# Relative attention on one core: every fourth copy of the placed offset scores on VectorE, and the sums over offsets cut in sixteen

## The chip, the cores and the metric

The program runs on one core of one Trainium2 chip. The core has TensorE (PE in the profile; PEld is its weight load), VectorE (DVE), ScalarE (ACT), GpSimd (POOL) and SyncE (SP, which here only issues DMAs). Each engine works through its own list of instructions in order, and the engines meet at semaphores. The metric is the device time of one execution in microseconds (us); lower is better.

## The reference, cut to what matters

The program computes two transformer layers: causal attention, a ternary feed-forward, a second attention with relative positions, and a routed expert feed-forward. The change is in the second attention alone:

```python
B, S, E, H, d = 16, 256, 256, 16, 16
qh, kh, vh = heads(q @ Wq.T + bq), heads(k @ Wk.T + bk), heads(v @ Wv.T + bv)   # (B, H, S, d)
qk = einsum('bhqd,bhkd->bhqk', qh, kh)
r_k = rel_emb(rk_table)                     # (S, S, d), by the offset k - q, clipped to 128
q_rk = einsum('bhqd,qkd->bhqk', qh, r_k)
attn = softmax((qk + q_rk) / sqrt(d))
w1 = einsum('bhqk,bhkd->bhqd', attn, vh)
r_v = rel_emb(rv_table)
w2 = einsum('bhqk,qkd->bhqd', attn, r_v)
out = (w1 + w2).reshape(B, S, E) @ Wo.T + bo
```

## The kernel before, in words

`relative_attention` takes four batch elements with their 16 heads at a time (64 rows, `BH`) and a quarter of the queries (64, `CQ`). That makes 16 portions of work, and each passes through a front and a back. `step(h)` does the front of portion h+1 and the back of portion h at once; h runs from -1 to 16, and I call it turn h. Turns 0 to 14 have both a front and a back. The scores of a portion are `score`, 128 keys by 2 key halves by 64 rows by 64 queries, in two buffers that take turns.

A turn has three stretches, written out by hand in each engine's list.

First stretch, sixteen slots (`for c in range(CH)`). The front places the offset scores q_rk of eight queries a slot: eight matmuls into one of two PSUM banks `ps_s` (line 1515), and ACT copies the bank into `score` (line 1386, semaphore `place_copied`). PE may place slot c when the copy of slot c-2 is done. In every second slot the back spreads the row maxima of four rows over the partitions (PE, line 1526), DVE subtracts them from the scores (`take_shift`, line 1275), and ACT takes the exponential (`take_exp`, line 1373). So ACT's list reads: two copies, one exponential, two copies, and so on.

Second stretch, sixteen slots. The front multiplies keys and queries (PE, line 1546) and DVE adds the product onto the placed scores (line 1296). The back weighs the values: 16 small matmuls a slot (line 1568) into the banks `ps_b`, and ACT copies the sums out (line 1406).

Third stretch, eight slots (`for c in range(MC)`). The front finds the row maxima: DVE takes the larger of the two key halves (`take_key_max`, line 1306), PE transposes it (line 1583), DVE reduces it (line 1313); after the eighth reduction PE turns the row maxima (lines 1602 and 1603) and DVE makes the shift of them (lines 1316 and 1318). The back computes w2: for each query a matmul of the scores with the rows of rv for that offset (line 1595), two of the sixteen pieces n behind each transposition. When a half of the pieces is done (`w2_done`), ACT copies it out (line 1412, `w2_copied`).

After the second of these copies SP issues 16 DMAs that move `w2_raw` to its places in `w2` (line 1114), POOL adds it to the sums of the values (line 1165, `av_added`), and in the next turn the tail of the portion follows (lines 1486 to 1498: two transpositions, the output product). Behind the 16 DMAs SP's list has, in order: the last part of the keys when a new group of four batch elements begins (line 1059, only behind turns 2, 6 and 10), the residual rows (line 1092), the queries of the portion after next (line 1049), and the rows of the batch elements to be projected next (lines 1029 and 1030).

Turns 0, 1, 4, 5, 8 and 9 carry the projections of the next group besides (`project`, in the slots of the first stretch and the beginning of the second): PE transposes and multiplies, ACT and DVE split the results in three bf16 parts, DVE normalises the rows (lines 1209 to 1218). The tail stands in the first stretch for turns whose h % 4 is 0 or 1, and in the second for the others. In turns 2, 6 and 10 the keys of the next group are loaded beside the third stretch: the first DMA of 1536 KB waits until all scores of the group are done.

Of the kernel before, what the change touches and what calls it, by code (L numbers as in the profile page):

```python
# [11 lines left out]
ACT = mybir.ActivationFunctionType  # L12
AX = mybir.AxisListType

P = 128
B, S, D = 16, 256, 256
# [839 lines left out]
def relative_attention(nc, x2, ctx, g_xattn, w_q, b_q, w_k, b_k, w_v, b_v, w_o, b_o, rk_t, rv_table, x3, pack, rv_ext):  # L856
# [31 lines left out]
    with ExitStack() as stack:  # L888
# [60 lines left out]

        placed, place_copied, scored, added = sem("placed"), sem("place_copied"), sem("scored"), sem("added")  # L950
        key_maxed, turned, maxed, max_turned, shift_ready = (sem(n) for n in ("key_maxed", "turned", "maxed", "max_turned", "shift_ready"))
# [14 lines left out]
        def fill_at(c):  # L966
            if c < CH:
                return c - 2 if c >= 2 else None
            return CH - 2 + (c - CH) // 2 if c % 2 == 0 and c < CH + 8 else None

        NORM_1 = 9

# [203 lines left out]
        def _(dve):  # L1177
# [69 lines left out]
            def step(h, front, back, tail, project_next):  # L1247
# [28 lines left out]

                for c in range(CH):
                    if back and c and c % 2 == 0:
                        take_shift(c // 2 - 1)
                    if tail and late == 0:  # L1280
                        take_tail(c)
                    if project_next and c >= 2:
                        project(u, fill_at(c))
                if back:
                    take_shift(MC - 1)
                for c in range(CH):
                    if project_next and fill_at(CH + c) is not None:
                        project(u, fill_at(CH + c))
                    if front:

                        k, h0 = c // 8, 4 * (c % 8)
                        if c % 8 == 0:
                            dve.wait_ge(place_copied, START + CH * (h + 1) + 8 + c)
                        dve.wait_ge(scored, START + CH * (h + 1) + c + 1)
                        part = by_query[1 - par][:, k, h0:h0 + 4]
                        dve.tensor_tensor(part, ps_s[c % 2][:].rearrange("p (c e q) -> p c q e", c=4, e=2), part, ALU.add).then_inc(added, 1)  # L1296
                    if tail and late == 1:
                        take_tail(c)
# [25 lines left out]
        def _(act):  # L1324
# [36 lines left out]
            def step(h, front, back, tail, project_next):  # L1361
# [17 lines left out]
                for c in range(CH):  # L1379
                    if front:  # L1380

                        act.wait_ge(placed, START + CH * (h + 1) + c + 1)
                        if c == 0 and back:
                            act.wait_ge(w2_done, START + 2 * h)
                        q0 = 8 * (c % 8)
                        act.activation(by_query[1 - par][:, c // 8, :, q0:q0 + 8, :],  # L1386
                                       ps_s[c % 2][:].rearrange("p (q c e) -> p c q e", c=HC, e=2), ACT.Copy).then_inc(place_copied, 1)
                    if back and c % 2 and c > 1:
# [29 lines left out]
        def _(pe):  # L1418
# [49 lines left out]
            def step(h, front, back, tail, project_next):  # L1468
# [33 lines left out]
                for c in range(CH):  # L1502
                    if front:
# [6 lines left out]
                        if c >= 2:  # L1510
                            pe.wait_ge(place_copied, START + CH * (h + 1) + c - 1)
                        for n in range(8):
# [21 lines left out]
                for c in range(CH):  # L1534
                    if project_next and fill_at(CH + c) is not None:
                        project(u, fill_at(CH + c))
                    if front:
# [3 lines left out]
                        if c < 2:  # L1541
                            pe.wait_ge(place_copied, START + CH * (h + 1) + 15 + c)
                        else:
                            pe.wait_ge(added, START + CH * (h + 1) + c - 1)
# [6 lines left out]
                    if back:  # L1551
# [20 lines left out]
                        if g % 8 == 7:  # L1572
                            ins.then_inc(av_done, 1)
                for c in range(MC):
                    if front:

                        if c == 0 and back:
                            pe.wait_ge(shifted, START + MC * h + MC)
                        if c >= 2:
                            pe.wait_ge(maxed, START + MC * (h + 1) + c - 1)  # L1580
                        pe.wait_ge(key_maxed, START + MC * (h + 1) + c + 1)
                        for n in range(4):
                            ins = pe.transpose(ps_t[c % 2][:, n * P:(n + 1) * P], key_max[c % 2][:, n * P:(n + 1) * P], ident[:])  # L1583
                        ins.then_inc(turned, 1)
                    if back:

                        if c % 4 == 0:
                            pe.wait_ge(av_copied, START + 2 * h + c // 4 + 1)
                        for n in range(2 * c, 2 * c + 2):
                            for k in range(NT):  # L1590
                                for j in range(4):
                                    q = NQ * j + n
                                    m = k * P + S - 1 - (back_first + q)
                                    out = ps_b[n // 8][32 * j:32 * j + 32, n % 8 * BH:(n % 8 + 1) * BH]
                                    ins = pe.matmul(out, rv[:, m * DH:m * DH + 32], by_query[par][:, k, :, q, :],  # L1595
                                                    start=(k == 0), stop=(k == NT - 1), skip_group_check=True,
                                                    tile_position=(0, 32 * j))
                        if c % 4 == 3:
                            ins.then_inc(w2_done, 1)
                if front:  # L1600
# [640 lines left out]
```

## Time and profile before

| | us |
|---|---|
| median of 3 runs | 2335.96 (2333.14 to 2336.88) |
| the profiled execution | 2330.6 |
| its span in the trace | 2328.8 |
| relative attention in it | about 617 to 1650 |
| PE busy, share of the span | 1753.9, 75% |
| DVE busy | 1224.7, 53% |
| ACT busy | 820.3, 35% |
| POOL busy | 656.4, 28% |

A row of the timeline gives the start in us from the span's start, the time that the merged instructions took, the engine (SPq is a DMA issue of SP), the line, what is written and read, and the count; in brackets the idle time of the engine before it and what ended that.
### The profile page before, as it was taken

The page shows a single profiled execution, that of the slowest core. Times are in us where ns is not written, and L with a number is a line of the kernel's source. Part 1 is how long each engine was busy: PE and PEld are TensorE (multiplying, and loading weights), DVE is VectorE, ACT ScalarE, POOL GpSimd, SP SyncE. Part 2 cuts the span into 40 slices and gives each one's busy share as a digit, 9 for nine tenths or more (in the row PEclk, how much of TensorE's full clock was granted, in tenths as well). Part 3 has the DMA queues.
Part 4 walks back from the last instruction along what each step waited for, and adds up shares of the span by engine and source line. Part 5 has one row for each costly group of instructions (what it writes and reads, how often), then busy time and mean ns, then how long its engine had stood idle before and what let it go on. Part 6 is the DMA issues. An engine that isn't in the chain of part 4 may idle for free. (4 is left out here: it accounts for less than half of the span.)

```text
span 2328.8 us, 52779 instructions
## 1 busy us (share of the span) xinstructions
PE 1753.9 (75%) x22307; PEld 1339.5 (58%) x22308; DVE 1224.7 (53%) x2352; ACT 820.3 (35%) x1484; POOL 656.4 (28%) x594
## 2 busy tenths in 40 slices
PE   5999998289564888888889887796567566676665
PEld 3777776178443666666667665674345354454443
DVE  5666665377323667665766666574377611111113
ACT  2555554133131443444344443342165511111110
POOL 2111210067320110011011100100100078888882
PEclk9999999699775788787879887787577688989896
DMA  6787864222235123222322232101122155566567
GB/s 142 149 157 136 153 134 88 74 73 91 96 111 104 38 74 65 59 63 74 74 52 72 64 76 41 43 21 24 54 71 80 52 139 122 120 133 123 126 123 235
DMA packets 224844, 216.79 MB, mean 93 GB/s; under 512 B 62724, under 2 KB 200430, under 8 KB 224096
## 3 DMA queue, kind: packets, MB, share of 16 engines
q1 hardware_dynamic: 194080, 179.01, 32.4%
q0 software_dynamic: 24576, 27.05, 6.9%
q10 hardware_dynamic: 5952, 7.35, 0.9%
q8 instruction: 177, 2.90, 0.5%
q14 instruction: 59, 0.48, 0.1%
HBM read 147.08 MB, written 72.45 MB: 94 GB/s over the span
## 5 line engine op out<-in xcount | busy, mean ns | idle before, releaser
L1296 DVE TENSOR_TENSOR r_score<-r_ps_s,r_score 128x512 f32<-128x512 f32 x256 | 172.7, 689 | 66.3 <-PE r_ps_s L1546 62.4
L2104 DVE TENSOR_TENSOR e_hT<-e_sil,e_ps_gu 128x256 f32<-128x256 f32 x64 | 27.0, 421 | 322.8 <-ACT e_sil L2126 322.8
L1386 ACT ACTIVATE r_score<-r_ps_s 128x512 f32<-128x512 f32 x256 | 145.8, 613 | 101.3 <-PE r_ps_s L1515 100.0
L1275 DVE TENSOR_TENSOR r_score<-r_score,r_ps_t 128x1024 f32<-128x1024 f32 x128 | 154.6, 1218 | 47.2 <-PE r_ps_t L1526 45.6
L1515 PE MATMUL r_ps_s<-r_q,r_rk 96*128 96x64 bf16 x2048 | 148.4, 236 | 26.5 <-ACT r_score L1386 13.5
L2133 ACT ACTIVATE e_y<-e_ps_y,k_rows 128x256 f32<-128x256 f32 x128 | 53.6, 470 | 323.4 <-DMA slots_in_scratch<-e_y,k_token 166.3
L1165 POOL TENSOR_TENSOR r_avT<-r_avT,r_w 128x1024 f32<-128x1024 f32 x16 | 37.7, 2354 | 453.4 <-DMA r_w<-r_w_raw 453.4
L1515 PEld LDWEIGHTS r_ps_s<-r_q,r_rk 96*128 96x128 bf16 x2048 | 128.2, 119 | 55.5 <-ACT r_score L1386 25.2
L2068 POOL DMA_INDIRECT k_rows<-rows_w_scratch,k_token x128 | 134.9, 1054 | 88.8 <-issue 87.9
L332 DVE TENSOR_REDUCE a_row_max<-a_ps_max 128x2 f32<-128x512 f32 (+1 forms) x192 | 130.4, 684 | 53.2 <-PE a_ps_max L482 30.6
L1546 PE MATMUL r_ps_s<-r_q,r_k 96*128 96x64 bf16 x2048 | 115.3, 203 | 45.3 <-DMA r_k<-parts_scratch 30.5
L1373 ACT ACTIVATE r_score<-r_score 128x1024 f32<-128x1024 f32 x128 | 136.8, 1080 | 24.9 <-DVE r_score L1275 24.2
L424 ACT ACTIVATE a_p<-a_ps_exp 128x512 f32<-128x512 f32 x192 | 111.7, 595 | 87.9 <-PE a_ps_exp L503 62.8
L2169 PE MATMUL e_ps_last<-e_wd,e_h_last 128*64 128x256 f32 x128 | 43.9, 428 | 117.1 <-DVE e_h_last L2105 115.1
L1546 PEld LDWEIGHTS r_ps_s<-r_q,r_k 96*128 96x128 bf16 x2048 | 85.0, 103 | 77.5 <-DMA r_k<-parts_scratch 31.5
L1568 PE MATMUL r_ps_b<-r_score,r_v_all 128*32 128x64 f32 x4096 | 118.1, 238 | 0.0
L1595 PE MATMUL r_ps_b<-r_score,r_rv 128*32 128x64 f32 x4096 | 104.6, 248 | 15.3 <-issue 15.3
L1313 DVE TENSOR_REDUCE r_row_max<-r_ps_t 128x4 f32<-128x512 f32 x128 | 88.5, 691 | 39.0 <-PE r_ps_t L1583 37.1
L2082 POOL DMA_INDIRECT base_scratch<-e_y,k_token x64 | 102.4, 1599 | 20.2 <-issue 19.0
L2082 POOL DMA_INDIRECT slots_in_scratch<-e_y,k_token x64 | 102.4, 1600 | 19.5 <-issue 18.9
L1595 PEld LDWEIGHTS r_ps_b<-r_score,r_rv 128*32 128x32 f32 x4096 | 80.3, 118 | 38.0 <-issue 38.0
L694 POOL TENSOR_TENSOR f_h_lo<-f_h,f_h_hi 128x512 fp32r<-128x512 f32 x64 | 88.5, 1387 | 34.2 <-DVE f_h_hi L765 34.2
(297 smaller groups left out, 4135.4 us busy)
## 6 DMA issues: line engine op xcount, KB each, us to landing
a_q<-parts_scratch SPq DMA_DIRECT2D x96, 128.0 KB, 4.1
a_k<-parts_scratch SPq DMA_DIRECT2D x96, 128.0 KB, 6.7
r_q<-parts_scratch SPq DMA_DIRECT2D x96, 128.0 KB, 3.1
e_wg<-in_L_ffn_expert_wg SPq DMA_DIRECT2D x64, 128.0 KB, 2.4
e_wu<-in_L_ffn_expert_wu SPq DMA_DIRECT2D x64, 128.0 KB, 3.1
e_wd<-in_L_ffn_expert_wd SPq DMA_DIRECT2D x64, 128.0 KB, 3.2
r_k<-parts_scratch SPq DMA_DIRECT2D x4, 1536.0 KB, 14.3
rows_w_scratch<-m_row SPq DMA_DIRECT2D x8, 640.0 KB, 3.3
```

The costliest lines, as they stand in the source:

```text
L332: dve.tensor_reduce(row_max[:, t, h0:h0 + n], ps_max[s % 2][:].rearrange("p (h k) -> p h k", h=n), AX.X, ALU.max).then_inc(maxed, 1)
L424: act.activation(out.rearrange("p h q -> p (h q)"), ps_exp[c % 2][:], ACT.Exp).then_inc(expd, 1)
L1275: dve.tensor_tensor(part, part, bcast(ps_t[m % 2][:], NT), ALU.add).then_inc(shifted, 1)
L1296: dve.tensor_tensor(part, ps_s[c % 2][:].rearrange("p (c e q) -> p c q e", c=4, e=2), part, ALU.add).then_inc(added, 1)
L1373: act.activation(part, part, ACT.Exp, scale=float(DH) ** -0.5).then_inc(expd, 1)
L1386: act.activation(by_query[1 - par][:, c // 8, :, q0:q0 + 8, :], ps_s[c % 2][:].rearrange("p (q c e) -> p c q e", c=HC, e=2), ACT.Copy).the ...
L1515: ins = pe.matmul(ps_s[c % 2][:, n * BH:(n + 1) * BH], rk6[:, j:j + P], q_now[:, :, q, :], start=True, stop=True)
L1546: ins = pe.matmul(ps_s[c % 2][:, n * CQ:(n + 1) * CQ], k6[:, h0 + n, k * P:(k + 1) * P], q_now[:, (h0 + n) // 2, :, n % 2], start=True, st ...
L1568: ins = pe.matmul(ps_b[g // 8][32 * j:32 * j + 32, (g % 8) * CQ:(g % 8 + 1) * CQ], v_all[:, first:first + 32], by_query[par][:, k, hd // 2 ...
L1595: ins = pe.matmul(out, rv[:, m * DH:m * DH + 32], by_query[par][:, k, :, q, :], start=(k == 0), stop=(k == NT - 1), skip_group_check=True, ...
L2068: pool.indirect_dma_start(out=rows[u][:, c, :], out_offset=None, in_=rows_w, in_offset=bass.IndirectOffsetOnAxis(ap=token[:, e * C + c:e * ...
L2082: pool.indirect_dma_start(out=sums[e % 2], out_offset=bass.IndirectOffsetOnAxis(ap=token[:, e * C + c:e * C + c + 1], axis=0), in_=y[e % 2 ...
```

## The change

Two things change. First, in the first stretch DVE takes the copies of slots 1, 5, 9 and 13, and ACT the other twelve. `place_copied` becomes two semaphores, and `wait_copied` picks the one that belongs to a slot. Second, the third stretch of PE is one loop over the sixteen pieces of w2, and the eight transpositions stand behind pieces 1, 2, 4, 6, 8, 10, 12 and 14: pieces 0 and 1 are ahead of the first transposition, and one piece, not two, is behind the last.

```diff
+        def copied_by_dve(c):
+            return c % 4 == 1
+
+        def wait_copied(eng, h, c):
+            if copied_by_dve(c):
+                eng.wait_ge(dve_copied, START + 4 * h + c // 4 + 1)
+            else:
+                eng.wait_ge(act_copied, START + 12 * h + c + 1 - (c + 3) // 4)
+        TURN_AFTER = (1, 2, 4, 6, 8, 10, 12, 14)
...
                 for c in range(CH):
+                    if front and copied_by_dve(c):
+                        dve.wait_ge(placed, START + CH * (h + 1) + c + 1)
+                        if c == 1 and back:
+                            dve.wait_ge(w2_done, START + 2 * h)
+                        q0 = 8 * (c % 8)
+                        dve.tensor_copy(by_query[1 - par][:, c // 8, :, q0:q0 + 8, :],
+                                        ps_s[c % 2][:].rearrange("p (q c e) -> p c q e", c=HC, e=2)).then_inc(dve_copied, 1)
                     if back and c and c % 2 == 0:
                         take_shift(c // 2 - 1)
...
                         if c % 8 == 0:
-                            dve.wait_ge(place_copied, START + CH * (h + 1) + 8 + c)
+                            wait_copied(dve, h + 1, c + 7)
+                            wait_copied(dve, h + 1, c + 5)
...
-                    if front:
+                    if front and not copied_by_dve(c):
                         act.wait_ge(placed, START + CH * (h + 1) + c + 1)
...
                         if c >= 2:
-                            pe.wait_ge(place_copied, START + CH * (h + 1) + c - 1)
+                            wait_copied(pe, h + 1, c - 2)
...
                         if c < 2:
-                            pe.wait_ge(place_copied, START + CH * (h + 1) + 15 + c)
+                            wait_copied(pe, h + 1, 14 + c)
...
-                for c in range(MC):
-                    if front:
-                        ...
-                    if back:
-                        if c % 4 == 0:
-                            pe.wait_ge(av_copied, START + 2 * h + c // 4 + 1)
-                        for n in range(2 * c, 2 * c + 2):
-                            ...
+                def turn_keys(c):
+                    if c == 0 and back:
+                        pe.wait_ge(shifted, START + MC * h + MC)
+                    if c >= 2:
+                        pe.wait_ge(maxed, START + MC * (h + 1) + c - 1)
+                    pe.wait_ge(key_maxed, START + MC * (h + 1) + c + 1)
+                    for n in range(4):
+                        ins = pe.transpose(ps_t[c % 2][:, n * P:(n + 1) * P], key_max[c % 2][:, n * P:(n + 1) * P], ident[:])
+                    ins.then_inc(turned, 1)
+                def weigh_offsets(n):
+                    if n % 8 == 0:
+                        pe.wait_ge(av_copied, START + 2 * h + n // 8 + 1)
+                    for k in range(NT):
+                        for j in range(4):
+                            ...
+                    if n % 8 == 7:
+                        ins.then_inc(w2_done, 1)
+                for n in range(2 * MC):
                     if back:
+                        weigh_offsets(n)
+                    if front and n in TURN_AFTER:
+                        turn_keys(TURN_AFTER.index(n))
```

How the lists read at three places. PE at the beginning of the third stretch of turn 0, before (r_v_all: weighing of the values; r_cT, r_xT: transpositions of the key maxima; r_rv: pieces of w2, 8 matmuls each):

```order
L1568 MATMUL r_ps_b<-r_score,r_v_all 32x64 x8
L1583 MATMUL r_ps_t<-r_ident,r_cT 128x128 x4
L1595 MATMUL r_ps_b<-r_score,r_rv 32x64 x16
L1583 MATMUL r_ps_t<-r_ident,r_xT 128x128 x4
L1595 MATMUL r_ps_b<-r_score,r_rv 32x64 x16
L1583 MATMUL r_ps_t<-r_ident,r_cT 128x128 x4
L1595 MATMUL r_ps_b<-r_score,r_rv 32x64 x16
```

and the same place now:

```order
L1588 MATMUL r_ps_b<-r_score,r_v_all 32x64 x8
L1613 MATMUL r_ps_b<-r_score,r_rv 32x64 x16
L1602 MATMUL r_ps_t<-r_ident,r_cT 128x128 x4
L1613 MATMUL r_ps_b<-r_score,r_rv 32x64 x8
L1602 MATMUL r_ps_t<-r_ident,r_xT 128x128 x4
L1613 MATMUL r_ps_b<-r_score,r_rv 32x64 x16
L1602 MATMUL r_ps_t<-r_ident,r_cT 128x128 x4
```

Two pieces moved ahead of the first transposition, and each later transposition has one piece more ahead of it than it had. PE at the end of the same stretch, before (r_row_max: the turn of the row maxima):

```order
L1583 MATMUL r_ps_t<-r_ident,r_cT 128x128 x4
L1595 MATMUL r_ps_b<-r_score,r_rv 32x64 x16
L1583 MATMUL r_ps_t<-r_ident,r_xT 128x128 x4
L1595 MATMUL r_ps_b<-r_score,r_rv 32x64 x16
L1602 MATMUL r_ps_t<-r_ident,r_row_max 32x128
L1603 MATMUL r_ps_t<-r_ident,r_row_max 32x128
```

and now:

```order
L1602 MATMUL r_ps_t<-r_ident,r_cT 128x128 x4
L1613 MATMUL r_ps_b<-r_score,r_rv 32x64 x16
L1602 MATMUL r_ps_t<-r_ident,r_xT 128x128 x4
L1613 MATMUL r_ps_b<-r_score,r_rv 32x64 x8
L1626 MATMUL r_ps_t<-r_ident,r_row_max 32x128
L1627 MATMUL r_ps_t<-r_ident,r_row_max 32x128
```

One piece stands between the last transposition and the turn of the row maxima, where two stood. DVE at the beginning of a turn without projections, before (L1318: the shift; L1275: shifts of the portion at the back; L1296: additions in the second stretch):

```order
L1316 TENSOR_SCALAR r_shift<-r_ps_t 64x128
L1318 SCALAR_TENSOR_TENSOR r_shift<-r_ps_t,r_shift 32x128
L1275 TENSOR_TENSOR r_score<-r_score,r_ps_t 128x2x512 x8
L1296 TENSOR_TENSOR r_score<-r_ps_s,r_score 128x512 x3
L1260 RECIPROCAL r_rden<-r_ps_proj 128x16
```

and now:

```order
L1336 TENSOR_SCALAR r_shift<-r_ps_t 64x128
L1338 SCALAR_TENSOR_TENSOR r_shift<-r_ps_t,r_shift 32x128
L1295 COPY r_score<-r_ps_s 128x32x16
L1286 TENSOR_TENSOR r_score<-r_score,r_ps_t 128x2x512 x2
L1295 COPY r_score<-r_ps_s 128x32x16
L1286 TENSOR_TENSOR r_score<-r_score,r_ps_t 128x2x512 x2
L1295 COPY r_score<-r_ps_s 128x32x16
L1286 TENSOR_TENSOR r_score<-r_score,r_ps_t 128x2x512 x2
L1295 COPY r_score<-r_ps_s 128x32x16
```

Four copies joined DVE's list, the first ahead of the first shift and each of the others between two pairs of shifts; ACT's list lost the same four.

## Rows read from the trace of the kernel before

**Rows 1.** The page: the span.
```profile
span 2328.8 us, 52779 instructions
```

**Rows 2.** Stretches: us, busy PE PEld DVE ACT POOL, PEclk, DMA share, GB/s.
```profile
820.58:855.10 34.52, 29.60 (x232) 23.35 (x233) 17.01 (x34) 23.11 (x42) 7.75 (x8) 0.75 0.37 97
...
872.66:884.48 11.82, 10.52 (x289) 8.16 (x289) 10.77 (x17) 1.20 (x2) 0.00 (x0) 1.00 0.01 3
884.48:899.19 14.71, 12.88 (x163) 9.94 (x164) 9.35 (x10) 13.84 (x23) 1.62 (x1) 0.67 0.15 39
899.19:915.43 16.24, 16.23 (x404) 12.65 (x404) 13.40 (x22) 3.52 (x5) 2.02 (x2) 0.88 0.27 67
915.43:934.32 18.89, 13.05 (x289) 9.98 (x289) 10.77 (x17) 1.20 (x2) 0.00 (x0) 0.81 0.88 140
...
970.17:983.29 13.12, 11.82 (x289) 9.07 (x289) 10.78 (x17) 1.20 (x2) 0.00 (x0) 0.87 0.02 4
...
1426.74:1442.34 15.60, 12.76 (x289) 9.76 (x288) 12.31 (x17) 1.20 (x2) 1.89 (x1) 0.78 0.01 2
```

**Rows 3.** Timeline of PE, third stretch of turn 1.
```profile
873.89 0.63 PE L1583 MATMUL r_ps_t<-r_ident,r_cT 128*128 128x128 f32 x4 [1.23 <-DVE r_cT L1306]
874.45 0.79 PE L1595 MATMUL r_ps_b<-r_score,r_rv 128*32 128x64 f32 x32
875.17 0.66 PE L1583 MATMUL r_ps_t<-r_ident,r_xT 128*128 128x128 f32 x4
...
883.04 0.65 PE L1583 MATMUL r_ps_t<-r_ident,r_xT 128*128 128x128 f32 x4
...
884.48 0.28 PE L1602 MATMUL r_ps_t<-r_ident,r_row_max 128*32 128x128 f32 x1
```

**Rows 4.** Timeline of DVE, third stretch of turn 1.
```profile
874.56 0.69 DVE L1313 TENSOR_REDUCE r_row_max<-r_ps_t 128x4 f32<-128x512 f32 x1 [0.21 <-PE r_ps_t L1583]
...
882.41 0.69 DVE L1313 TENSOR_REDUCE r_row_max<-r_ps_t 128x4 f32<-128x512 f32 x1
883.73 0.69 DVE L1313 TENSOR_REDUCE r_row_max<-r_ps_t 128x4 f32<-128x512 f32 x1 [0.63 <-PE r_ps_t L1583]
```

**Rows 5.** Timeline of ACT, end of turn 1 and first stretch of turn 2.
```profile
884.49 0.60 ACT L1412 ACTIVATE r_w_raw<-r_ps_b 128x512 f32<-128x512 f32 x1 [4.66 <-PE r_ps_b L1595]
...
888.00 1.06 ACT L1373 ACTIVATE r_score<-r_score 128x1024 f32<-128x1024 f32 x1
888.95 1.08 ACT L1386 ACTIVATE r_score<-r_ps_s 128x512 f32<-128x512 f32 x2
...
898.45 1.17 ACT L1386 ACTIVATE r_score<-r_ps_s 128x512 f32<-128x512 f32 x2
```

**Rows 6.** Timeline of PE, first stretch of turn 2.
```profile
889.60 1.11 PE L1515 MATMUL r_ps_s<-r_q,r_rk 96*128 96x64 bf16 x16 [0.47 <-ACT r_score L1386]
890.64 0.60 PE L1526 MATMUL r_ps_t<-r_shift,r_pick_row 64*128 64x128 bf16 x4
```

**Rows 7.** Groups of DVE instructions by shape: busy us, mean ns.
```profile
L1275 DVE TENSOR_TENSOR r_score<-r_score,r_ps_t 128x1024 f32<-128x1024 f32 x128 | 154.6, 1218 | 47.2 <-PE r_ps_t L1526 45.6
...
L2097 DVE COPY e_xT<-e_ps_turn 128x512 f32<-128x512 f32 x64 | 43.8, 684 | 14.7 <-PE e_ps_turn L2149 14.7
```

**Rows 8.** Timeline of SP and PE, turns 3 and 12.
```profile
935.08 11.95 SPq L1114 DMA_DIRECT2D r_w<-r_w_raw  x16
947.12 0.52 SPq L1059 DMA_DIRECT2D r_k<-parts_scratch  x1
...
954.03 0.61 PE L1546 MATMUL r_ps_s<-r_q,r_k 96*128 96x64 bf16 x8 [4.72 <-DMA r_k<-parts_scratch]
...
1457.81 1.11 PE L1486 MATMUL r_ps_b<-r_ident,r_avT 128*128 128x128 f32 x4 [7.81 <-POOL r_avT L1165]
```

**Rows 9.** Timeline of SP and PE, third stretch of turn 2.
```profile
915.09 14.76 SPq L1059 DMA_DIRECT2D r_k<-parts_scratch  x2
...
931.27 1.07 PE L1595 MATMUL r_ps_b<-r_score,r_rv 128*32 128x64 f32 x27 [4.62 <-issue]
```

**Rows 10.** Waits (us in all, times, longest), and DVE in turn 0.
```profile
DVE r_stats L1209 <- DMA r_x_in<-x_scratch: 13.9, 10, 4.1
...
762.87 0.75 DVE L1209 BATCH_NORM_STATS2 r_stats<-r_x_in 128x6 f32<-128x256 f32 x2
```

More of the change, by code:

```diff
@@ L948, in relative_attention @@
         packed_q = [sem(f"packed_q{n}") for n in range(2)]
-        placed, place_copied, scored, added = sem("placed"), sem("place_copied"), sem("scored"), sem("added")
+        placed, act_copied, dve_copied, scored, added = (sem(n) for n in ("placed", "act_copied", "dve_copied", "scored", "added"))
         key_maxed, turned, maxed, max_turned, shift_ready = (sem(n) for n in ("key_maxed", "turned", "maxed", "max_turned", "shift_ready"))
@@ L1386, in step @@
                         act.activation(by_query[1 - par][:, c // 8, :, q0:q0 + 8, :],
-                                       ps_s[c % 2][:].rearrange("p (q c e) -> p c q e", c=HC, e=2), ACT.Copy).then_inc(place_copied, 1)
+                                       ps_s[c % 2][:].rearrange("p (q c e) -> p c q e", c=HC, e=2), ACT.Copy).then_inc(act_copied, 1)
                     if back and c % 2 and c > 1:
@@ L1573, in step @@
                             ins.then_inc(av_done, 1)
-                for c in range(MC):
-                    if front:
[L1577 to L1584, printed above, removed]
-                    if back:
-                        if c % 4 == 0:
-                            pe.wait_ge(av_copied, START + 2 * h + c // 4 + 1)
-                        for n in range(2 * c, 2 * c + 2):
[L1590 to L1599, printed above, removed]
@@ new lines, in weigh_offsets @@
+                def weigh_offsets(n):
[3 more added lines that the diff above has]
+                        for j in range(4):
+                            q = NQ * j + n
+                            m = k * P + S - 1 - (back_first + q)
+                            out = ps_b[n // 8][32 * j:32 * j + 32, n % 8 * BH:(n % 8 + 1) * BH]
+                            ins = pe.matmul(out, rv[:, m * DH:m * DH + 32], by_query[par][:, k, :, q, :],
+                                            start=(k == 0), stop=(k == NT - 1), skip_group_check=True,
+                                            tile_position=(0, 32 * j))
+                    if n % 8 == 7:
+                        ins.then_inc(w2_done, 1)
```

## The prediction

> **What bounds the kernel now.** The page comes first: the span is 2328.8 us, the execution 2330.6, so 1.8 us lie outside the trace [rows 1]. The change touches one stage of it, sixteen turns between 759 and 1619 us, so I cut each turn into its three stretches with the table of stretches [rows 2]. In the third stretch PE is busy 10.5 of 11.82 us and DVE 10.77; in the first stretch of turn 2, which carries no projections, ACT is busy 13.84 of 14.71. In the first stretch of turn 1, which does, no engine is full (29.60, 17.01 and 23.11 of 34.52). The bound therefore changes inside a turn, and the timelines say what ends each wait.
>
> Third stretch: PE waits 1.23 us for the first key maximum, then a transposition and two pieces of w2 take 1.31 us each time [rows 3]. DVE's pair of a key maximum and a reduction takes the same 1.31: six pairs between 874.56 and 882.41. Only at the end does DVE stand idle, 0.63 us, since the last transposition is late [rows 4]. So both engines are full in between, and slack lies at the two ends.
>
> First stretch without projections: ACT repeats two copies and an exponential without a gap, 1.90 us a time, five times from 888.95 to 898.45 [rows 5]; an exponential starts 0.95 us before the next copies, so a copy in the row costs 0.475. PE waits for those copies; placing two slots takes it 1.04 us up to the spread of the maxima, which takes about 0.55 more [rows 6].
>
> Third view, the long way round: SP needs 12 us for the 16 DMAs of w2, and what follows in its list comes later still. The keys for turn 3 are issued at 947.12 and PE takes them up at 954.03 after a wait of 4.72; in turn 12 PE waits 7.81 for POOL, which waits for the same DMAs [rows 8]. DVE waits ten times for the rows to be normalised, 13.9 us in all [rows 10]; in the turns with projections those rows stand behind the same DMAs. In all these places the turn is tied to the end of the last piece of w2, not to the first stretch.
>
> **Third stretch, part by part.** Nothing is added: the same 16 pieces and 8 transpositions in another order. Two pieces are about 0.72 us (874.45 to 875.17) and fit into the wait of 1.23, so the first transposition stays at 873.89. From there PE has one piece (0.36), the second transposition (0.59), two pieces (0.72), and the third starts at 876.1; at 1.31 a turn the eighth starts at 882.65. Before it was 883.04 [rows 3]. It can't be earlier than the eighth key maximum, which ends at 882.4 because the reduction behind it starts at 882.41 [rows 4]. The last reduction starts 0.69 behind the start of its transposition, as it did (883.04 to 883.73), so at 883.34, and ends 0.39 earlier. One piece instead of two covers it, 0.36 of 0.69, and the rest shows as a wait, which that sum has counted already. So 0.39 us a turn. Nine turns (0, 1, 4, 5, 7, 8, 9, 13, 14) have this stretch at 11.8 us and the full clock: 3.5 us. Turns 3 and 12 are 13.1 us at a clock of 0.87 [rows 2]: there PE holds up DVE part of the time and the moved pieces are worth more; between 0.39 and about 1.1 for two pieces at the low clock (27 records took 1.07 [rows 9]) I take 0.7, so 1.4. Turn 11 is 15.60 at 0.78: 1.0. Bounds for one turn: 1.23 (the whole first wait goes) and -0.33 (nothing is gained ahead and the reduction lies open): I take 0.39, which is the count of DVE's slack at the end.
>
> Turns 2, 6 and 10 get nothing. PE stops there for 4.62 us with no releaser ("issue") in the middle of its pieces while the 1536 KB of keys are moving, and goes on about 16 us after that DMA was issued [rows 9]. What comes before the stop is gained for nothing and what comes after is the same number of matmuls: 0, between -0.4 and +0.4.
>
> That stop looks like instructions arriving late. The Trainium skill says (Runtime: NRT & Kernel Launch, section Instruction fetch mechanics) that crossing a block boundary of instructions is mostly hidden. By that rule the stop would be something else, and the three turns would gain 0.39 like the others, 1.2 us in all; by the row, whose length follows the key DMA, they gain nothing. No run here has yet parted the two.
>
> **What the earlier last piece releases.** ACT began its second copy of w2 at 884.49 [rows 5]. The last piece now follows the eighth transposition directly: 883.24 to about 883.6, and the copy starts near 883.68, which is 0.81 earlier, while the turn itself ends 0.39 earlier. Where the next turn is tied to those DMAs, it gains the difference, 0.42, as well. That is behind turns 0, 3, 4, 8 (rows to be normalised), 11, 12 and 14 (POOL's sum): 7 x 0.42 = 2.9 us. Bounds: 0 (another wait takes over) and 7 x 0.84.
>
> **First stretch without projections.** ACT gives up copies 5, 9 and 13 between 888.95 and the copy of slot 14: 3 x 0.475 = 1.43. DVE's copy of slot 1 stands ahead of the first shift. The trace has DVE copy a PSUM bank of this size in 684 ns [rows 7], and PE's spread comes only just after the placing, so the first shift and the first exponential slip by about 0.1. Left are 1.3 us. DVE has room: two shifts of 1.22 and a copy of 0.68 are 3.1 us for four slots, ACT would need 2 x 0.95 + 3 x 0.475 = 3.33, PE at the low clock about 3.2. Since the three are close, the bounds are 0 and 1.9 (4 x 0.475). ACT's fewer copies therefore count only where nothing else is tied later. Turns 3, 7 and 11 wait for the keys at the end of the stretch (4.72), turns 12 and 13 for POOL in its middle (7.81) [rows 8]: a faster ACT makes those waits longer. Turns 2, 6, 10 and 14 remain: 4 x 1.3 = 5.2 us.
>
> **Turns with projections.** ACT isn't full there, so its copies are no gain. On DVE a copy stands ahead of the first shift and the normalisation behind it, some 0.36 later. In five of six turns DVE then waits for the rows' DMA in any case [rows 10]; in turn 0 it doesn't (762.87 has no wait), so 0.4 us are lost. The other three copies stand before work that waits for PE or ACT. If that cover fails, each costs up to 0.68.
>
> **The sum.** 3.5 + 1.4 + 1.0 + 2.9 + 5.2 - 0.4 = 13.6 us. Against the profiled execution that is 2330.6 - 13.6 = 2317.0. The median of the runs is 5.4 above that execution, so I predict 2335.96 - 13.6 = 2322 us.
>
> **The rivals.**
> One half pays. Either DVE, which is full at 1.31 a pair, sets the third stretch to its last instruction, or the three engines of the first stretch hold each other up in the ring of two banks. For it: 10.77 busy of 11.82 [rows 2], and 3.33, 3.2 and 3.1 lie close. Against: DVE's open 0.63 [rows 4]. The gain is 13.6 - 5.9 = 7.7 or 13.6 - 5.2 = 8.4: 2328.
>
> The clock rises. In the first stretch of turn 2 TensorE has a granted clock of 0.67 and in the second 0.88; in the third of turn 1 it has 1.00 [rows 2], that is, it moves between 1.2 and 2.4 GHz. A clock of 0.88 over 16.24 us is 3.9 us at the lower level, and pieces of w2 cost 1.4 times as much there, so a first stretch that stays at the upper one gives about 1.3 us to the second in turns 2, 6, 10 and 14, and up to 1.3 in the third of turns 3 and 12: some 7 us more, 2315. For it: two waits of PE shrink. Against: 0.475 us in four slots is little.
> The page on TensorE: Matmul & The Clock Gate of the Trainium skill (section What's actually happening) says that the low clock is the resting state and that activity lifts it, which is this rival's direction. The trace agrees in that the third stretch, after dense work, is at 1.00.
>
> Slower: DVE becomes the hinge of the turns with projections. A copy waits in DVE's list for PE's placing, behind it wait the shifts, the normalisation and the splits, and PE waits for those. If all four copies come onto the path, one of them behind a shift of 1.22 that waits itself, a turn loses 4 x 0.684 + 1.22 = 3.95 us, six turns 23.7, of which 0.4 are counted: 2322 + 23.3 = 2345. From 2.3 us a turn on it decides the sign. For it: PE waits there for normalised rows as it is, and the ten waits of 13.9 us are only 1.4 each. Against: DVE is busy 17.01 of 34.52, so a copy mostly fills a gap. At half that price the time is 2334.
>
> **How the numbers follow.** The forecast has 0.47 (its own range 2317 to 2326), one half 0.21, the clock 0.12, the slower case 0.07 at its full price and 0.13 at about half (2334). A measurement of this kernel can't tell less than 0.2%, 4.7 us, from no change. Below 2331.3 lie the first three cases, between there and 2340.6 the last at half price, above it the same at full price: faster 0.80; same 0.13; slower 0.07. The range 2314 to 2333 leaves out some of the clock case and the slower one.
>
> **What would show it.** The wait ahead of the first transposition falls from 1.23 to about 0.5; the reduction of the last key maximum starts 0.6 to 0.7 behind the one before it plus a small gap, with a stretch of 11.4 us in place of 11.82. ACT's second copy of w2 starts before the turn of the row maxima. The first stretch of turn 2 is 13.4 us in place of 14.71, and that of turns 3, 7 and 11 is as long as before or longer relative to its start, ended by the keys. A first stretch of turn 1 over 36 us speaks for the slower rival, a PEclk near 1 in turn 2 for the clock. If the first stretch of turn 2 is 14.7 as before, the step with 5.2 was wrong; if the third is 11.8, the one with 5.9 was.

## The result, and the profile after

In thirteen runs each, the changed kernel has a median of 2319.93 us and the kernel before 2331.97. The ratio of the two is 0.9951, with a 95% interval of 0.9935 to 0.9967: 11.4 us faster, between 7.7 and 15.2. That is half a percent, small but clear of the noise. The forecast was 13.6. The profiled execution's span is 2308.1 us, 20.7 shorter than that of before, but two executions of one kernel lie apart by that much too (before 2316 to 2339, after 2310 to 2325), so I compare stretches, not spans.

The page of the changed kernel, its first lines:

```profile
span 2308.1 us, 52796 instructions
## 1 busy us (share of the span) xinstructions
PE 1738.1 (75%) x22308; PEld 1329.5 (58%) x22308; DVE 1258.5 (55%) x2416; ACT 793.1 (34%) x1420; POOL 656.3 (28%) x594
```

64 copies went from ACT to DVE (ACT had 1484 instructions, DVE 2352). The stretches that answer to [rows 2], with the same columns (first of turn 1, third of turn 1, the three of turn 2, third of turns 3 and 11):

```profile
818.88:852.62 33.74, 28.83 (x232) 23.04 (x233) 19.39 (x38) 20.99 (x38) 7.75 (x8) 0.80 0.39 99
...
870.18:881.66 11.48, 10.47 (x290) 7.91 (x280) 10.53 (x17) 1.54 (x3) 0.00 (x0) 1.00 0.01 3
881.66:895.17 13.51, 12.63 (x164) 9.95 (x164) 11.24 (x13) 11.86 (x19) 0.64 (x1) 0.69 0.12 29
895.17:911.93 16.76, 16.76 (x417) 13.26 (x420) 13.68 (x22) 3.51 (x5) 3.00 (x2) 0.85 0.29 76
911.93:931.75 19.82, 12.11 (x289) 8.96 (x280) 10.54 (x17) 1.49 (x3) 0.00 (x0) 0.83 0.83 133
...
966.80:978.28 11.48, 10.47 (x290) 7.91 (x280) 10.53 (x17) 1.52 (x3) 0.00 (x0) 1.00 0.02 4
...
1416.24:1430.55 14.31, 11.74 (x289) 8.77 (x280) 12.33 (x17) 1.53 (x3) 1.90 (x1) 0.88 0.02 5
```

Three things matter here: the third stretch of turn 1 fell from 11.82 to 11.48, the first of turn 2 from 14.71 to 13.51, and the second behind it grew from 16.24 to 16.76, at a granted clock of 0.85 where it had been 0.88. PE in the third stretch of turn 1, for [rows 3]:

```profile
871.41 0.63 PE L1602 MATMUL r_ps_t<-r_ident,r_cT 128*128 128x128 f32 x4 [0.64 <-DVE r_cT L1326]
...
872.39 0.66 PE L1602 MATMUL r_ps_t<-r_ident,r_xT 128*128 128x128 f32 x4
...
880.22 0.66 PE L1602 MATMUL r_ps_t<-r_ident,r_xT 128*128 128x128 f32 x4
...
881.66 0.28 PE L1626 MATMUL r_ps_t<-r_ident,r_row_max 128*32 128x128 f32 x1 [0.37 <-DVE r_row_max L1333]
```

The wait ahead of the first transposition fell from 1.23 to 0.64, and a new one of 0.37 stands before the turn of the row maxima. DVE there, for [rows 4]:

```profile
872.08 0.69 DVE L1333 TENSOR_REDUCE r_row_max<-r_ps_t 128x4 f32<-128x512 f32 x1 [0.21 <-PE r_ps_t L1602]
...
873.28 0.68 DVE L1333 TENSOR_REDUCE r_row_max<-r_ps_t 128x4 f32<-128x512 f32 x1
...
879.61 0.69 DVE L1333 TENSOR_REDUCE r_row_max<-r_ps_t 128x4 f32<-128x512 f32 x1
880.91 0.69 DVE L1333 TENSOR_REDUCE r_row_max<-r_ps_t 128x4 f32<-128x512 f32 x1 [0.61 <-PE r_ps_t L1602]
```

From one reduction to the next DVE takes 1.20 at first (872.08 to 873.28), not 1.31. So 1.31 is PE's pace and not DVE's, and the 0.61 before the last reduction is still open. ACT at the end of turn 1 and in turn 2, for [rows 5]:

```profile
881.37 0.60 ACT L1432 ACTIVATE r_w_raw<-r_ps_b 128x512 f32<-128x512 f32 x1 [4.59 <-PE r_ps_b L1613]
...
885.31 1.06 ACT L1393 ACTIVATE r_score<-r_score 128x1024 f32<-128x1024 f32 x1
886.28 0.58 ACT L1406 ACTIVATE r_score<-r_ps_s 128x512 f32<-128x512 f32 x1
...
894.36 1.12 ACT L1406 ACTIVATE r_score<-r_ps_s 128x512 f32<-128x512 f32 x2
```

The copy of w2 begins 0.29 before the turn of the row maxima (before: 0.01 behind it). SP and PE in turns 3 and 12, for [rows 8]:

```profile
932.13 10.91 SPq L1125 DMA_DIRECT2D r_w<-r_w_raw  x16
943.14 0.52 SPq L1070 DMA_DIRECT2D r_k<-parts_scratch  x1
...
950.30 0.61 PE L1566 MATMUL r_ps_s<-r_q,r_k 96*128 96x64 bf16 x8 [4.98 <-DMA r_k<-parts_scratch]
...
1444.67 1.12 PE L1506 MATMUL r_ps_b<-r_ident,r_avT 128*128 128x128 f32 x4 [6.70 <-POOL r_avT L1176]
```

And the stop in turn 2, for [rows 9]:

```profile
911.59 0.32 SPq L1070 DMA_DIRECT2D r_k<-parts_scratch  x1
...
927.42 0.44 PE L1613 MATMUL r_ps_b<-r_score,r_rv 128*32 128x64 f32 x6 [6.74 <-issue]
```

PE goes on 15.8 us behind the issue of the key DMA, about as before (16.2), though it stopped sooner: the wait grew from 4.62 to 6.74.

What the earlier last piece of w2 is worth shows best in turn 15, which has nothing but a back. PE takes up POOL's sum there, before (the turn begins at 1589.10) and after (it begins at 1571.34):

```profile
1603.54 1.12 PE L1486 MATMUL r_ps_proj<-r_ident,r_avT 128*128 128x128 f32 x4 [4.14 <-POOL r_avT L1165]
```

```profile
1585.48 1.11 PE L1506 MATMUL r_ps_proj<-r_ident,r_avT 128*128 128x128 f32 x4 [3.84 <-POOL r_avT L1176]
```

That is 14.44 us behind the turn's begin before and 14.14 after.

### The profile page after: what moved, and what is told of

Read it like the earlier page. It is cut to its first block and busy times, and to the rows that moved or that the text cites. A ratio compares the mean times of both kernels' runs of the same rounds, so it can differ in the third digit from the quotient of the medians.

```text
span 2308.1 us, 52796 instructions
## 1 busy us (share of the span) xinstructions
PE 1738.1 (75%) x22308; PEld 1329.5 (58%) x22308; DVE 1258.5 (55%) x2416; ACT 793.1 (34%) x1420; POOL 656.3 (28%) x594
## 5 line engine op out<-in xcount | busy, mean ns | idle before, releaser
L1406 ACT ACTIVATE r_score<-r_ps_s 128x512 f32<-128x512 f32 x192 | 111.5, 601 | 113.0 <-PE r_ps_s L1535 111.8
L2106 POOL DMA_INDIRECT base_scratch<-e_y,k_token x64 | 102.4, 1600 | 20.7 <-issue 19.0
## 6 DMA issues: line engine op xcount, KB each, us to landing
r_k<-parts_scratch SPq DMA_DIRECT2D x4, 1536.0 KB, 14.3
```

What stands on the lines that cost most here:

```text
L2106: pool.indirect_dma_start(out=sums[e % 2], out_offset=bass.IndirectOffsetOnAxis(ap=token[:, e * C + c:e * C + c + 1], axis=0), in_=y[e % 2 ...
```

## The experiments

Times are the ratio to the kernel before, run on the same chip. Stretches are from each one's trace.

**Each half alone, and both again.** `b_only` has the new order alone: `copied_by_dve` is never true, and all copies are on ACT. `a_only` has the copies alone: the third stretch is as before (both edits in short):

```diff
-                for n in range(2 * MC): ...            # a_only: the loop over MC with two pieces
+                for c in range(MC): ...                # behind each transposition
-            return c % 4 == 1                          # b_only
+            return False
```

> The new order of the third stretch alone; all 16 copies of placed scores are on ScalarE as before. Theory (the sum of the prediction): the third stretches give about 5.9 us and the w2 DMAs that start earlier another 2.9, so 8 to 9 us faster than before (ratio 0.9962). Its trace should show third stretches of 11.48 us in the turns at the full clock and first stretches of turns 2, 6, 10 and 14 at 14.7. Rival (the copies carry the change): no more than 3 us faster. Rival (the last reduction lies open and eats what the first wait gave): within 1 us of before.

> VectorE takes the copies of slots 1, 5, 9 and 13, the third stretch keeps its old order. Theory: the first stretches of turns 2, 6, 10 and 14 fall from 14.71 to 13.5 us, 4.8 in all, of which the second stretches behind them may give back up to 2 (they were 16.2 to 16.8 before and 16.8 to 17.2 with the whole change, at a lower granted clock): 3 to 5 us faster than before (ratio 0.998 to 0.9987). Third stretches stay at 11.82. Rival (VectorE is the hinge of the turns with projections): those turns grow and the kernel is no faster or slower than before. Rival (the copies carry the change): 8 us or more faster.

> The changed kernel once more, beside its two halves on one chip. If the halves add, its gain is that of the two others together, 11 to 14 us (ratio 0.994 to 0.9953). If each uncovers the other's bound, it is more than the sum; if they go for the same waits (the keys, the sum of POOL), less. Its trace tells which stretches differ between two executions of one kernel: theory expects the first stretches of 13.51 and the third of 11.48 again to 0.05, and the turns with projections to wander by 1 to 2 us with the granted clock.

Measured: b_only 0.9969 (0.9950 to 0.9988), 7.2 us; a_only 0.9997 (0.9976 to 1.0017), 0.7; the changed kernel again 0.9950 (0.9928 to 0.9971), 11.6. First stretch of turn 2 and third of turn 12, of a_only:

```profile
883.47:896.98 13.51, 12.63 (x164) 9.96 (x164) 11.24 (x13) 12.14 (x19) 0.44 (x1) 0.67 0.10 24
...
1473.73:1486.80 13.07, 11.78 (x289) 9.08 (x289) 10.77 (x17) 1.20 (x2) 0.00 (x0) 0.87 0.01 3
```

and of b_only:

```profile
889.21:903.94 14.73, 12.88 (x164) 9.91 (x164) 9.35 (x10) 13.57 (x23) 1.74 (x1) 0.68 0.16 40
...
1477.92:1489.40 11.48, 10.47 (x289) 7.91 (x281) 10.54 (x17) 1.54 (x3) 0.00 (x0) 1.00 0.01 4
```

The halves act where they were said to. The new order seems to give most of the time, but the two intervals overlap a little. Of the copies' 4.8 us (four first stretches, 58.9 to 54.0) the second stretches behind them take some back: 65.6 and 65.8 us in all with ACT's sixteen copies, 67.5, 66.0, 67.1 and 66.9 in the traces of the changed kernel (twice), a_only and a_light, and up to 68.3 in the later ones with twelve. Whether a_only gains 3 us or nothing is within its interval. The sum of the halves, 7.9, and the whole, 11.6, can't be told apart either.

The second trace of the changed kernel shows one place where executions differ. Second stretch of turn 1, first and second execution:

```profile
852.62:870.18 17.56, 15.44 (x413) 12.16 (x415) 13.50 (x22) 4.54 (x9) 2.80 (x4) 1.00 0.22 54
```

```profile
857.40:877.68 20.28, 18.18 (x413) 14.12 (x415) 13.66 (x22) 4.53 (x9) 2.80 (x4) 0.83 0.18 45
```

The same instructions take 2.7 us more at a granted clock of 0.83 than at 1.00. No count of work explains it, so differences of that kind are no ground for a reading.

**ACT keeps its copies in the turns with projections.**

```diff
-            return c % 4 == 1
+            return c % 4 == 1 and not the turn has projections
```

> The whole change, but in the six turns with projections (0, 1, 4, 5, 8, 9) ScalarE keeps all sixteen copies. Theory: the copies on VectorE neither help nor hurt there by more than 0.4 us a turn, so this is within 2 us of the changed kernel. Rival (VectorE is the hinge there): this is faster than the changed kernel by 2 us or more, with shorter first stretches in those turns. Rival (ScalarE's relief helps there too; the traces of before and after differ by 4 us over these six stretches): this is slower than the changed kernel by 3 to 4 us.

Measured: 0.9953 (0.9931 to 0.9974), like the changed kernel. The first stretches of the six turns add to 201.6 us, with DVE's copies 201.1 and 199.9. So DVE is no hinge there: that rival has fallen at both its prices, 12 and 23 us. The rival by which DVE's copies save 3 to 4 us there isn't borne out by these sums (0.5 and 1.7), but the intervals don't exclude it.

**Transpositions earlier.** `TURN_AFTER = (1, 2, 4, 6, 7, 9, 11, 12)`.

> The changed kernel with the transpositions behind pieces 1, 2, 4, 6, 7, 9, 11 and 12, so that three pieces of w2, not one, stand behind the last. Theory: in the changed kernel TensorE's pace of 1.31 us sets the third stretch, VectorE alone can do a key maximum and a reduction in 1.20; with the eighth transposition at the eighth key maximum the last reduction starts about 0.9 earlier and the third stretch falls from 11.48 to about 10.8 in the twelve turns without a stop. The end of the last piece stays where it was, so turns tied to the w2 DMAs gain nothing: 3 to 7 us faster than the changed kernel. Rival (VectorE sets the stretch): it stays at 11.48.

Measured: 0.9936 (0.9914 to 0.9959), about 3 us better than the changed kernel, which the intervals don't separate. Its trace shows the gain. Third stretch of turn 1:

```profile
875.54:886.62 11.08, 10.44 (x290) 7.95 (x281) 10.30 (x17) 1.23 (x2) 0.00 (x0) 1.00 0.01 3
```

It is 11.08 in every turn without a stop but turn 11 (12.63). DVE isn't the bound. PE is: it waits 0.64 us ahead of the first transposition and otherwise works without a gap, 10.44 us, which together is the whole stretch. I had said 10.8; the 0.64 is what neither order filled.

**The w2 DMAs on two engines.** Where the next turn has no projections, POOL issues six of the sixteen (in short; POOL's sum then waits for both semaphores):

```diff
+        def by_pool(h, j, q):
+            return not next_projects and 4 * j + q >= 10
-                            sp.dma_start(w2[...], w2_raw[...]).then_inc(w2_moved, 16)
+                            if not by_pool(h, j, q): sp.dma_start(...).then_inc(w2_moved, 16)
+                            # and in POOL's list, behind w2_copied:
+                            if by_pool(h, j, q): pool.dma_start(...).then_inc(w2_pooled, 16)
```

> The changed kernel; where the next turn has no projections, GpSimd issues six of the sixteen w2 DMAs and SyncE ten. Theory (these turns are tied to the 11 to 12 us of issues): the keys of turns 3, 7 and 11 and the sum before the tail of turns 12, 13 and 15 come 3 to 4 us earlier, 15 to 22 us faster than the changed kernel. Rival (the keys and the residual rows come late for another reason, or GpSimd's own issues take over a microsecond each): less than 5 us. Rival (the stop of turns 2, 6 and 10 holds those turns): no change in turns 3, 7 and 11.

Measured: 0.9837 (0.9808 to 0.9867), some 26 us better than the changed kernel by the ratios, more than the 15 to 22 expected. Issues of SP and POOL behind turn 2, and PE at the keys:

```profile
938.34 7.31 SPq L1134 DMA_DIRECT2D r_w<-r_w_raw  x10
945.75 0.52 SPq L1078 DMA_DIRECT2D r_k<-parts_scratch  x1
```

```profile
938.61 2.90 POOL L1200 DMA_DIRECT2D r_w<-r_w_raw  x6 [38.06 <-ACT r_w_raw L1449]
```

```profile
952.77 0.61 PE L1583 MATMUL r_ps_s<-r_q,r_k 96*128 96x64 bf16 x8 [1.34 <-DMA r_k<-parts_scratch]
```

The first stretches of turns 3, 7 and 11 fell by 11.6 us in all, those of 12 and 13 by 7.4, the second of turn 15 by 3.6. What the expectation lacked is the third stretch of turn 11, 14.31 to 11.48. So these turns were tied to w2's DMAs, as the prediction had it.

**The stop of turns 2, 6 and 10.** First the keys in six DMAs of 512 KB, then in four:

```diff
-    KEY_READS = ((0, 3), (3, 2), (5, 1))
+    KEY_READS = ((0, 1), (1, 1), (2, 1), (3, 1), (4, 1), (5, 1))     # keys_split, five ahead of w2
+    KEY_READS = ((0, 2), (2, 1), (3, 2), (5, 1))                     # keys_four, three ahead of w2
```

> The changed kernel; the keys come in six DMAs of 512 KB, each waiting for the one before, in place of 1536, 1024 and 512 KB (five of them before the w2 DMAs, one behind, as before by bytes). Theory: TensorE's stop of 5 to 7 us in turns 2, 6 and 10 is instructions that arrive late beside the key DMA, so shorter DMAs with gaps between them shorten it to under 3 us, 6 to 12 us faster. Rival (the stop follows the mean load of the DMA engines, which stays): stop as before. Rival (the stop belongs to a place in the instruction list): stop as before at the same instruction.

> The changed kernel with the keys in DMAs of 1024, 512, 1024 and 512 KB in place of 1536, 1024 and 512, three of them before the w2 DMAs. Theory (the stop of turns 2, 6 and 10 is instructions arriving late behind the 1536 KB DMA, which keeps the DMA engines at a share of 0.9): with a gap after 7 us the stop shrinks to under 3 us or goes, the third stretches of these turns fall from 18.5 to 12 to 14 us; the first two DMAs take about as long in all as the one did (7.3 + 6.8 against 14.3), so turns 3, 7 and 11 stay tied as before: 12 to 18 us faster than the changed kernel. Rival (the stop is tied to the list's place or to any key DMA): stop as before. Rival (the gain comes back as a longer wait for the keys, as with six DMAs of 512 KB, where turns 3, 7 and 11 grew by 14 us each): within 3 us of the changed kernel.

Measured: keys_split 1.0077 (1.0048 to 1.0106), keys_four 0.9873 (0.9843 to 0.9903). Third stretch of turn 2 and the keys of turn 3, keys_split:

```profile
925.39:936.86 11.47, 10.46 (x289) 7.91 (x280) 10.52 (x17) 1.52 (x3) 0.00 (x0) 1.00 0.64 93
```

```profile
969.65 0.61 PE L1566 MATMUL r_ps_s<-r_q,r_k 96*128 96x64 bf16 x8 [19.22 <-DMA r_k<-parts_scratch]
```

and keys_four:

```profile
917.95:929.49 11.54, 10.54 (x289) 7.99 (x281) 10.53 (x17) 1.52 (x3) 0.00 (x0) 1.00 0.75 138
```

```profile
950.40 0.61 PE L1566 MATMUL r_ps_s<-r_q,r_k 96*128 96x64 bf16 x8 [7.33 <-DMA r_k<-parts_scratch]
```

In both the stop is gone, with the instructions in the same order. So neither the place in the list alone nor the mean rate (138 GB/s against 133) makes it; it needs the one DMA of 1536 KB. But the place counts too. In all eleven traces with a stop PE stands still behind the same number of instruction records of the stretch, in whatever order they come: behind 225 or 226 in turn 2, 235 in turn 6, 245 in turn 10. And it goes on 15.1 to 16.2 us behind the issue of that DMA. The list says where PE stops, the DMA says for how long, and a faster stretch only reaches the place sooner. That is how instructions arriving late would look. It is still an inference: no row names what PE waits for. keys_split loses more than it gains, because the five DMAs hold SP for 27 us and the w2 DMAs stand behind them:

```profile
925.05 27.36 SPq L1070 DMA_DIRECT2D r_k<-parts_scratch  x5
952.45 10.07 SPq L1125 DMA_DIRECT2D r_w<-r_w_raw  x16
```

keys_four gives back 5 of the 21 us as longer first stretches of turns 3, 7 and 11, which wait for the keys.

**VectorE takes eight copies.** `return c % 2 == 1`.

> The changed kernel with VectorE taking every second copy, eight of sixteen. Theory: ScalarE needs 2 x 0.95 + 2 x 0.475 = 2.85 us for four slots, VectorE 2 x 1.13 + 2 x 0.62 = 3.5, TensorE 3.1, so VectorE becomes the bound of the first stretch without projections: 14.0 us in place of 13.51, and the kernel is up to 2 us slower than the changed one. Rival (fewer copies on ScalarE always help): a first stretch under 13 us.

Measured: 0.9982 (0.9961 to 1.0002), 7 us behind the changed kernel, more than the 2 forecast, though the intervals overlap slightly. First stretch of turn 2, and DVE in it:

```profile
888.91:902.93 14.02, 13.47 (x164) 9.95 (x164) 12.88 (x17) 10.74 (x15) 1.35 (x1) 0.68 0.15 38
```

```profile
892.45 0.68 DVE L1293 COPY r_score<-r_ps_s 128x512 f32<-128x512 f32 x1
893.05 1.21 DVE L1284 TENSOR_TENSOR r_score<-r_score,r_ps_t 128x1024 f32<-128x1024 f32 x1
894.17 0.69 DVE L1293 COPY r_score<-r_ps_s 128x512 f32<-128x512 f32 x1
```

The stretch is 14.02 where 14.0 was worked out. DVE goes from copy to shift to copy without a gap, 1.72 us for two slots, and is the bound. (PE's busy time of 13.47 is for the same matmuls that took 12.63 in the changed kernel.) That is 2 us of the 7. Turns 0, 1, 4, 5, 8 and 9 add 4.8 in their first stretches, and the second stretch of turn 13 adds 6.2 at a granted clock of 0.57; one trace, one of the two slowest executions of its kernel, doesn't show how much of that the copies do.

**What the experiments point to.** The earlier transpositions with eight of the sixteen w2 DMAs on POOL in every turn; the same with the keys in four DMAs; and the first with all copies back on ACT.

> The changed kernel with the earlier transpositions (behind pieces 1, 2, 4, 6, 7, 9, 11, 12), and GpSimd issuing eight of the sixteen w2 DMAs in every turn. Theory: both gains add, 22 to 30 us faster than the changed kernel; turns 12 and 13 wait 1 us less for GpSimd's sum than with six of sixteen, and the second rows of turns 1, 5 and 9 come up to 4 us earlier, which shortens the waits of 1 to 2 us there. Rival (GpSimd, busy issuing at the turn's start, holds up the first normalisation): longer first stretches in turns 1, 4, 5, 8 and 9.

> pool_early with the keys in four DMAs. Theory: the gain of both, as far as the keys are not the end of the chain: 10 us below pool_early. Rival: the keys of turns 3, 7 and 11 arrive at the same absolute distance from the group's last scores, so what the stop gives back turns into a longer wait for them, and this equals pool_early.

> pool_early with all sixteen copies on ScalarE. Theory (the copies on VectorE pay only where no DMA is waited for later): with the DMAs earlier they pay in turns 3, 7 and 11 too, so taking them back costs 1.2 us in the first stretch of turns 2, 6, 10 and 14 and up to 1.2 in 3, 7 and 11: 5 to 8 us less what the second stretches give back, so 3 to 6 us slower than pool_early. Rival: no more than with the unchanged DMAs, 0 to 2 us.

Measured: pool_early 0.9732 (0.9701 to 0.9764), median 2265.5; pool_early_four 0.9692 (0.9659 to 0.9725), 2253.13 beside 2326.83 for the kernel before on that chip; pool_early_act 0.9781 (0.9752 to 0.9810). pool_early is some 50 us better than the changed kernel by the ratios, where 22 to 30 were expected. First stretches of turns 1 and 3 of pool_early:

```profile
819.61:849.26 29.65, 27.28 (x236) 22.09 (x232) 19.23 (x38) 21.39 (x38) 11.96 (x16) 0.83 0.44 113
...
928.14:943.09 14.95, 13.26 (x168) 10.13 (x164) 12.22 (x14) 13.24 (x20) 6.24 (x9) 0.61 0.49 77
```

The first stretches of turns 1, 5 and 9 each lose 4 us (33.7 to 29.7, 33.9 to 30.3, 34.5 to 30.2), 12 in all, where the expectation had waits of 1 to 2 us; those of turns 4 and 8 lose nothing. So of the turns with projections only those three are tied to the w2 DMAs. pool_early_four is the fastest: 3.1% below the kernel before. Its keys end first stretches of 17.7 to 17.9 us in turns 3, 7 and 11, so it gains 9 us more than pool_early (19.6 of the stops less 10.7 of longer waits), as its theory had put it.

pool_early_act is 0.5% slower than pool_early, 8.6 us in the sixteen turns, where 3 to 6 were expected: 4.8 in the first stretches of turns 2, 6, 10 and 14 and 2.6 in those of 3, 7 and 11. In turns 12 and 13 it is no slower (43.6 us against 44.4). On the kernel before the same copies gave 0.7 us. The intervals of the two ratios overlap by a hair (0.9752 to 0.9764), but both stand on the same runs of the kernel before, and their own four runs lie apart: 2259.7 to 2267.0 and 2271.8 to 2277.5.

## Why the prediction was right, point by point

The gain, 13.6 us forecast and 11.4 measured, and the time, 2322 forecast and 2319.93 measured, lie in the likeliest case's own range. The main steps were right, but how near the sum came is partly luck: turns 12 and 13 gave more than was counted, the second stretches and the stops took some away. The kernel before came out 4 us lower than in the three runs on which the forecast stood, so the gain is the fairer measure. Its steps:

- **Third stretch, 0.39 a turn in nine turns: right in size.** It is 0.34 in each of the nine, 3.1 us against 3.5: the last transposition starts 8.81 behind the first, where I had 8.76. One reading under it was wrong. It held both engines to be full at 1.31 a pair and the eighth key maximum to be a floor; but 1.31 is PE's pace, DVE can do 1.20, and in turns_early the last transposition starts 8.25 behind the first, below that floor of 8.5.
- **Turns 3 and 12, 0.7 each: mis-sized for turn 12.** It fell by 1.6, from 13.06 to 11.47. Its stretch began at the low clock before, and a_only shows 13.07 again, while the traces with the new order have 11.5 there, or 11.1 with the earlier transpositions. Turn 3 fell by as much but doesn't count: in a_only it is 11.82 without the new order. Turn 11 gave 1.3 against 1.0, but no half gave it alone (b_only 15.49, a_only 15.62), and it varies from 15.6 to 11.1 between the kernels.
- **The stops, nothing: right in the main.** The three stretches took 54.6 us before, 55.4 and 56.4 after and 55.7 in b_only: 0.3 to 0.6 lost a turn, at the edge of the bound of 0.4 or past it. PE reaches the stop 0.6 to 2.5 us sooner behind the key DMA and goes on at about the same distance from it.
- **What the earlier last piece releases, 2.9: right in kind, wrong in size and in one place.** The copy of w2 came earlier by 0.30 relative to the turn, not 0.42, and in turn 15 PE takes up POOL's sum earlier by just that. Turns 12 and 13 gained more than the 0.8 counted for them: 3.2, 1.3 and 1.9 in three traces with the new order, and 0.3 without. In turn 12 SP's sixteen issues also took 10.1 us in place of 11.1, in every trace with the new order in which SP issues all sixteen; why is open. Turns 1, 5 and 9 are tied, as pool_early shows, but their 0.4 can't be seen in the spread. Turn 4, which the sum took in, isn't tied: with the DMAs 4 us earlier it stays as it is. The row of ten waits misled: it summed turns that differ, and the longest, 4.1 of the 13.9 us, lies ahead of turn 0.
- **First stretch, 1.3 in four turns: right, 1.20**, 4.8 us against 5.2. The first exponential slipped by 0.13, as said (0.1). **The term that was missing is the second stretch behind it**, which gave back between 0.5 and 2.7 us.
- **Turns 3, 7 and 11 and 12 and 13 gain nothing from the copies: right**, and for 3, 7 and 11 the other way round too: with the DMAs earlier they gain (pool_early_act). For 12 and 13 they still don't.
- **The turns with projections, 0.4 lost: not to be measured.** The six first stretches add to between 197 and 207 us in the eleven traces in which SP issues all the w2 DMAs ahead of these turns.
- **The rivals.** One half pays: nearly so in the timing (7.2 and 0.7), but not for the reasons given, as both stretches shrank. The clock rises: not in the first stretch of turn 2 (0.67 and 0.69), only in the third of turns 3 and 12; the second stretches went the other way. Its price was also a little high: 3.9 us at 1.4 times the cost give back 1.1, not 1.3. Slower by DVE: refuted by a_light and by the first stretch of turn 1, 33.7 us where over 36 would have spoken for it.

What the Trainium skill says of instruction fetch (Runtime: NRT & Kernel Launch, section Instruction fetch mechanics), that a block's boundary is mostly hidden, would have added 1.2 us for turns 2, 6 and 10. They gained nothing, and a stop of 4.0 to 6.9 us went away with the 1536 KB DMA. So the time went the row's way and not by that rule. Whether a boundary is badly hidden here is another question: that holds only if the stop is instructions, which no row names.

## What to carry to other kernels

Ask of every stretch which wait ends last there before counting a faster engine: the copies gave 1.2 us a turn in four turns of fifteen, and in three more 0.9 a turn only once the DMA issues were out of the way. A chain of small DMA issues on one queue (16 issues, 10 to 12 us) tied more of this kernel than ACT did, and splitting the issues over two engines gave more than twice what the change did. And an idle time without a releaser beside a large DMA is worth one experiment that cuts the DMA.

## What the runs showed of the hardware that I had not expected

- A DMA of 1536 KB (48 partitions) took 14.3 us from issue to landing, one of 1024 KB (32 partitions) 7.3 (both in the changed kernel), one of 512 KB (16 partitions) 6.8 (keys_split): in these three the time follows no rate in bytes.
- POOL issued six DMAs of 16 KB in 2.90 us, SP ten in 7.31 (w2_pool).
- PE stood idle for 4 to 7 us beside the 1536 KB DMA, always behind the same number of instructions; a split in 1024 and 512 KB removed the stop at about the same GB/s.
- The same stretch of the same program took 17.56 us at a granted clock of 1.00 and 20.28 at 0.83 in two executions. Over the 35 runs of the kernel before on one chip the time falls as the mean granted clock rises, but that clock accounts for only a third of the variance, so what makes the rest of the 1% spread is open.
